# Cross attention with a mixture of experts: a third pair of score banks, and where the next keys are projected

### Which function is being tuned?

```python
def reference(x, ctx_1024, mask, Wq, bq, Wk, bk, Wv, bv, Wo, bo, ...):   # attention's weights, then the experts'
    def xattn(query, key, value, mask, ...):            # x (1, 1024, 128), ctx (1, 6404, 128), H = 16, HD = 8
        q = _split_heads(query @ Wq.T + bq)
        k = _split_heads(key @ Wk.T + bk)
        v = _split_heads(value @ Wv.T + bv)
        scores = jnp.einsum('bhqd,bhkd->bhqk', q, k) / jnp.sqrt(jnp.float32(HD))
        scores = jnp.where(mask[:, None, :, :], jnp.finfo(scores.dtype).min, scores)
        attn = jax.nn.softmax(scores, axis=-1)
        ctx = jnp.einsum('bhqk,bhkd->bhqd', attn, v)
        return merged_heads(ctx) @ Wo.T + bo
    def ffn(x, ...):                                    # 8 experts, F = 512, the 2 most likely of each token
        probs = jax.nn.softmax(jnp.einsum('bsd,ed->bse', x, gate_w), axis=-1)
        topk_probs, topk_idx = jax.lax.top_k(probs, 2)
        ...
    x = x + xattn(_layernorm(x), ctx_1024, ctx_1024, mask, ...)
    x = x + ffn(_layernorm(x), ...)
    return x
```

### What does the change do?

A third pair, banks 6 and 7, takes units 4, 7, 10 and 13 of a tile; the twelve others stay on the first two. A score waits for the exponential that last read its own pair, and the loop's body puts scores five and six units ahead of the value step. Both projections of the tile after next stand together in step 5, behind the exponential of unit 13, since they write bank 6; VectorE splits them in the same step. The next tile's keys are copied in step 5 instead of 7. The values are replaced in two halves: the first eight heads after step 3, the others kept aside in `vkept` and put in place at the tile's end. ScalarE's loop is split in a masked and an open one, as the other engines' are.

```diff
+PAIR_OF = [0, 1, 0, 1, 2, 0, 1, 2, 0, 1, 2, 0, 1, 2, 0, 1]
...
+        vkept = arenaC[:, 1040:1040 + H // 2 * (HD + 1)].rearrange("p (h d) -> p h d", h=H // 2)
...
+        def score_bank(u, masks):
+
+            return 2 * (u % 2) if masks else (0, 2, 6)[PAIR_OF[u % 16]]
...
-            def parts(i):
-                key_parts(i, s["kv"], i + 1, s["kch"])
-                value_parts(i, b6[:, 2 * P:3 * P])
+            def parts(i, copies):
+                kch, kt = s["kch"], b6[:, P:2 * P]
+                dve.wait_ge(s["kv"], i + 1)
+                nc.vector.tensor_scalar(kparts[:, 0, :], kt, qk_col[:, 1:2], None, ALU.add).then_inc(kch, 1)
+                dve.wait_ge(s["kp"], 2 * i + 2)
+                dve.wait_ge(s["vc"], copies)
+                nc.vector.tensor_copy(vnext[:, :, HD:HD + 1], keep[:, :].rearrange("p (h a) -> p h a", h=1).broadcast_to([P, H, 1]))
+                dve.wait_ge(kch, i * 4 + 1)
+                nc.vector.scalar_tensor_tensor(kres[:, 0, :], kt, qk_col[:, 1:2], kparts[:, 0, :], ALU.add, ALU.subtract).then_inc(kch, 1)
+                nc.vector.scalar_tensor_tensor(vnext[:, :, 0:HD], b6[:, 2 * P:3 * P].rearrange("p (h d) -> p h d", d=HD), keep[:, :],
+                                               bvk[:, :].rearrange("p (h d) -> p h d", d=HD), ALU.mult, ALU.add).then_inc(s["vn"], 1)
+                dve.wait_ge(kch, i * 4 + 2)
+                nc.vector.tensor_copy(kparts[:, 1, :], kres[:, 0, :]).then_inc(kch, 1)
+                dve.wait_ge(kch, i * 4 + 3)
+                nc.vector.tensor_tensor(kparts[:, 2, :], kres[:, 0, :], kparts[:, 1, :], ALU.subtract).then_inc(kch, 1)
...
-            def value_copy():
-                nc.vector.tensor_copy(vcur[:, :, 0:HD + 1], vnext[:, :, :]).then_inc(s["vc"], 1)
+            first_half, second_half = slice(0, H // 2), slice(H // 2, H)
+
+            def value_copy(heads):
+                nc.vector.tensor_copy(vcur[:, heads, 0:HD + 1], vnext[:, heads, :]).then_inc(s["vc"], 1)
...
-            value_copy()
+            value_copy(first_half)
+            value_copy(second_half)
             dve.wait_ge(s["k0_ps"], 2)
+            parts(1, 2)
             def tile_sums(i, masks):
                 for k in range(8):
-                    if k == 0:
-                        parts(i + 1)
                     if k == 1 and masks:
                         mask_in_bf16(i + 1)
-                    if k == 7:
+                    if k == 5 and masks:
+                        mask_copy(i + 1)
+                    if k == 5:
                         dve.wait_ge(s["qk"], i * 16 + 33)
                         key_copy(i, s["kr"], s["kc"])
-                    if k >= 1:
-                        add(i, k - 1)
-                    if k == 5 and masks:
-                        mask_copy(i + 1)
-                add(i, 7)
-                dve.wait_ge(s["vn"], i + 2)
-                value_copy()
+                    add(i, k)
+                    if k == 3:
+                        dve.wait_ge(s["vn"], i + 2)
+                        value_copy(first_half)
+                        nc.vector.tensor_copy(vkept[:, :, :], vnext[:, second_half, :]).then_inc(s["vc"], 1)
+                    if k == 5:
+                        parts(i + 2, i * 3 + 4)
+                dve.wait_ge(s["vc"], i * 3 + 4)
+                nc.vector.tensor_copy(vcur[:, second_half, 0:HD + 1], vkept[:, :, :]).then_inc(s["vc"], 1)
...
+            act.wait_ge(s["gen_ready"], 1)
+            partial = act.value_load(plan[0:1, 66:67], min_val=0, max_val=T)
...
-            with act.Fori(0, n) as i:
+
+            def exponentials(i, masks):
                 for u in range(16):
+                    b = score_bank(u, masks)
                     act.wait_ge(s["qk"], i * 16 + u + 18)
                     act.wait_ge(s["pv"], i * 8 + u // 2 + 1)
-                    nc.scalar.activation(probs[u % 8], bank[:, 2 * (u % 2):2 * (u % 2) + 2, :].rearrange("p a b -> p (a b)"),
+                    nc.scalar.activation(probs[u % 8], bank[:, b:b + 2, :].rearrange("p a b -> p (a b)"),
                                          ACT.Exp, scale=SCALE).then_inc(s["ex"], 1)
+            with act.If(partial):
+                with act.Fori(0, partial) as i:
+                    exponentials(i, True)
+            with act.If(n - partial):
+                with act.Fori(partial, n) as i:
+                    exponentials(i, False)
+
+            act.wait_ge(s["ex"], n * 16 + 2)
+            act.sem_inc(s["ex"], 1)
             act.wait_ge(s["pv"], n * 8 + 4)
-            act.sem_inc(s["ex"], 2)
+            act.sem_inc(s["ex"], 1)
...
-                    last = mm(bank[:, 2 * (u % 2) + a, :], keys[rows, g, :], qS[rows, g, cols], start=not hides, stop=True, tile_position=(64 * a, 0))
+                    last = mm(bank[:, score_bank(u, hides) + a, :], keys[rows, g, :], qS[rows, g, cols], start=not hides, stop=True, tile_position=(64 * a, 0))
                 last.then_inc(s["qk"], 1)
             def scores(i, u, ui, tile, hides):
-                pe.wait_ge(s["ex"], i * 16 + ui + 1)
+                before = 2 if hides else next(d for d in range(2, 8) if PAIR_OF[(u - d) % 16] == PAIR_OF[u])
+                pe.wait_ge(s["ex"], i * 16 + ui + 3 - before)
                 if hides:
                     hide(u, tile)
                 products(u, hides)
@@ -1381,8 +1420,8 @@
                 pe.wait_ge(s["ex"], i * 16 + 2 * k + 4)
                 pe.wait_ge(s["ac"], i * 8 + k + 1)
-                if k == 0:
-                    pe.wait_ge(s["vc"], i + 1)
+                if k % 4 == 0:
+                    pe.wait_ge(s["vc"], i * 3 + 1 + k // 4)
...
-            def tile_steps(i, hides):
+            def next_projections(i, hides):
+                pe.wait_ge(s["vn"], i + 2)
+                if not hides:
+                    pe.wait_ge(s["ex"], i * 16 + 16)
+                project(i + 2, s["cb"], s["kv"], True)
+
+            def masked_steps(i):
                 for k in range(8):
                     values(i, k)
-                    if k == 3 and hides:
+                    if k == 3:
                         mask_turn(i + 1)
                     if k == 6:
                         pe.wait_ge(s["kc"], i + 3)
-                        if hides:
-                            pe.wait_ge(s["mc"], i + 2)
-                    scores(i, (2 * k + 4) % 16, 2 * k + 4, i + (k >= 6), hides)
-                    if k == 2:
-                        pe.wait_ge(s["vn"], i + 2)
-                        project_keys(i + 2, s["cb"])
-                    if k == 4:
-                        project_values().then_inc(s["kv"], 1)
-                    scores(i, (2 * k + 5) % 16, 2 * k + 5, i + (k >= 6), hides)
+                        pe.wait_ge(s["mc"], i + 2)
+                    scores(i, (2 * k + 4) % 16, 2 * k + 4, i + (k >= 6), True)
+                    if k == 5:
+                        next_projections(i, True)
+                    scores(i, (2 * k + 5) % 16, 2 * k + 5, i + (k >= 6), True)
+
+            def open_steps(i):
+                for k in range(8):
+                    values(i, k)
+                    scores(i, (2 * k + 5) % 16, 2 * k + 5, i, False)
+                    if k == 5:
+                        next_projections(i, False)
+                        pe.wait_ge(s["kc"], i + 3)
+                    if k == 7:
+                        pe.wait_ge(s["vn"], i + 3)
+                    scores(i, (2 * k + 6) % 16, 2 * k + 6, i, False)
             with pe.If(partial):
                 with pe.Fori(0, partial) as i:
-                    tile_steps(i, True)
+                    masked_steps(i)
             with pe.If(n - partial):
+                pe.wait_ge(s["vn"], partial + 2)
+                products(4, False)
                 with pe.Fori(partial, n) as i:
-                    tile_steps(i, False)
+                    open_steps(i)
             def sums_turn(half):
@@ -1437,7 +1491,7 @@
                 last.then_inc(s["u_ps"], 1)
             pe.wait_ge(s["ac"], n * 8 + 2)
-            pe.wait_ge(s["vc"], n + 1)
+            pe.wait_ge(s["vc"], n * 3 + 2)
```

More of the change, by code:

```diff
@@ L1361, in hide @@
                 for a in range(2):
-                    mm(bank[:, 2 * (u % 2) + a, :], nbig[:, :], maskT[:, bass.ds(tile % 2, 1), cols].rearrange("p a q -> p (a q)"), start=True, stop=False)
+                    mm(bank[:, score_bank(u, True) + a, :], nbig[:, :], maskT[:, bass.ds(tile % 2, 1), cols].rearrange("p a q -> p (a q)"), start=True, stop=False)
             def products(u, hides):
```

### Where does the old version spend its time?

How to read it: one execution, slowest core, us unless ns; L and a number is a source line. 1 busy time by engine, 2 the same in 40 slices (tenths; PEclk the granted TensorE clock), 3 DMA queues, 4 the chain that set the end, 5 groups by cost and what they waited for, 6 DMA issues and landing times.

```text
span 312.6 us, 6449 instructions
## 1 busy us (share of the span) xinstructions
PE 263.4 (84%) x1938; PEld 131.0 (42%) x1941; DVE 176.8 (57%) x431; ACT 229.9 (74%) x366; POOL 80.6 (26%) x137
## 2 busy tenths in 40 slices
PE   2589989999989999989999989896689969999940
PEld 2455645222222222222222222225478858998930
DVE  4799975445454545454545454547796625766723
ACT  4449787999999999999999999972687314545510
POOL 8892013101010101010101010503027836544430
PEclk9999999999999999999999999999999998999995
DMA  7999691101010101010101010189801136111015
GB/s 206 361 399 406 251 208 25 40 4 38 4 36 6 35 7 35 7 34 8 34 8 34 8 33 9 32 304 324 114 13 51 45 80 187 34 36 35 27 44 191
DMA packets 29011, 29.31 MB, mean 94 GB/s; under 512 B 15341, under 2 KB 22913, under 8 KB 28864
## 3 DMA queue, kind: packets, MB, share of 16 engines
q1 hardware_dynamic: 27536, 26.21, 27.8%
q0 software_dynamic: 1456, 2.86, 3.0%
HBM read 21.62 MB, written 7.45 MB: 93 GB/s over the span
## 4 chain that ended last, share of the span: by engine, by line
PE 41%; issue 17%; ACT 14%; DVE 13%; POOL 6%; DMA 4%; DVEq 1%; ACTq 1%; POOLq 0%; SPq 0%
PE bank L1388 13%; ACT w2T L1077 10%; PE bank L1370 7%; POOL xs_dram L497 5%; PE bank L1501 4%; PE bank L1238 3%; PE bank L1509 3%; ACT arenaB L1077 3%; PE bank L1200 2%; DVE arenaB L953 1%; PE bank L1264 1%; DMA x_sb<-in_x_dram 1%; PE bank L1148 1%; DMA arenaA<-ys_dram 1%; DVE arenaB L959 1%
## 5 line engine op out<-in xcount | busy, mean ns | idle before, releaser
L763 DVE TENSOR_TENSOR arenaA<-bank,arenaA 128x512 f32<-128x512 f32 x80 | 55.2, 690 | 80.0 <-PE bank L1388 80.0
L1077 ACT ACTIVATE arenaB<-bank 128x1024 f32<-128x1024 f32 x80 | 77.5, 1021 | 2.5 <-PE bank L1370 0.3
L1077 ACT ACTIVATE w2T<-bank 128x1024 f32<-128x1024 f32 x80 | 76.6, 1030 | 3.2 <-PE bank L1370 2.7
L1370 PE MATMUL bank<-qS,keys 64*128 64x512 bf16 x328 | 63.0, 386 | 10.7 <-ACT w2T L1077 7.6
L1370 PEld LDWEIGHTS bank<-qS,keys 64*128 64x128 bf16 x328 | 15.7, 93 | 98.4 <-ACT w2T L1077 51.3
L1110 ACT ACTIVATE mask_u<-bank,arenaB 128x128 f32<-128x128 f32 x92 | 26.1, 368 | 33.3 <-PE bank L1501 33.3
L1388 PE MATMUL bank<-arenaB,vcur 128*32 128x512 f32 x320 | 42.6, 604 | 2.7 <-DVE vcur L756 2.5
L417 POOL CAST keep<-flags 128x1 f32 x12 | 2.2, 187 | 158.8 <-DVE arenaC L655 138.5
L1388 PE MATMUL bank<-w2T,vcur 128*32 128x512 f32 x320 | 42.6, 605 | 0.0
L1501 PE MATMUL bank<-arenaB 128*128 128x128 f32 x184 | 26.7, 292 | 2.4 <-DVE arenaB L945 2.4
L1501 PEld LDWEIGHTS bank<-arenaB 128*128 128x128 f32 x184 | 23.3, 200 | 5.0 <-DVE arenaB L945 4.8
(11 more groups left out here) (320 smaller groups left out, 340.2 us busy)
## 6 DMA issues: line engine op xcount, KB each, us to landing
mask_u<-in_L_ffn_w_dram SPq DMA_DIRECT2D x2, 2048.0 KB, 10.5
mask_u<-in_mask_BxSxS_bk_dram SPq DMA_DIRECT2D x6, 560.5 KB, 12.6
ctx_sb<-in_ctx_dram SPq DMA_DIRECT2D x3, 768.0 KB, 12.7
qS<-qparts_dram SPq DMA_DIRECT2D x4, 448.0 KB
mask_u<-in_mask_BxSxS_bk_dram SPq DMA_DIRECT2D x6, 240.0 KB, 10.8
keys_in<-kparts_dram SPq DMA_DIRECT2D x40, 32.0 KB
mask_u<-in_mask_BxSxS_bk_dram SPq DMA_DIRECT2D x1, 1121.0 KB, 7.2
qparts_dram<-arenaA SPq DMA_DIRECT2D x2, 512.0 KB, 7.7
```

The lines of the kernel that those rows point to most:

```text
L763: nc.vector.tensor_tensor(a, bank[:, 4 + k % 2, :], a, ALU.add).then_inc(s["ac"], 1)
L1077: nc.scalar.activation(probs[u % 8], bank[:, 2 * (u % 2):2 * (u % 2) + 2, :].rearrange("p a b -> p (a b)"), ACT.Exp, scale=SCALE).then_inc ...
L1370: last = mm(bank[:, 2 * (u % 2) + a, :], keys[rows, g, :], qS[rows, g, cols], start=not hides, stop=True, tile_position=(64 * a, 0))
```

### How long did it take before?

| what | value |
|---|---|
| time, median of 3 | 314.69 us (314.69 to 314.72) |
| profiled execution | 314.32 us, span 312.6 us |
| TensorE (PE) busy | 263.4 us, 84% |
| ScalarE (ACT) busy | 229.9 us, 74% |
| VectorE (DVE) busy | 176.8 us, 57% |
| mean granted clock of TensorE | 0.982 |

### Did it help?

Run time went down by 3.0%.

| | before | after |
|---|---|---|
| median of 6 runs each | 314.69 us (314.17 to 315.49) | 305.19 us (304.19 to 306.41) |
| ratio, 95% interval | | 0.9698 (0.9674 to 0.9722) |
| profiled execution | 314.32 us, span 312.6 us | 304.70 us, span 303.0 us |
| TensorE, ScalarE, VectorE busy | 84%, 74%, 57% | 85%, 74%, 59% |

What follows compares the result with a forecast made beforehand. ScalarE was taken to bound the kernel where the change acts, with TensorE's order delaying its scores. 314.7 us, less 8.1 us saved in the loop, plus 0.7 us at its end, gave 307.3 us, range 305.0 to 310.5.

Steps and rivals of the forecast that it cites:

- scores with a longer lead: In the tile loop: scores only two exponentials ahead delay ScalarE; a third pair for most removes mid-tile waits; tile loses 1.1 us.
- The value copy as a delay of the old kernel: Ahead of each tile's first value product: the copy delays TensorE, 0.24 us plus hand-over; the change removes it there.
- The projections: In the old loop: a projection between two scores delays TensorE; projections take 2 x 0.42 us per tile.
- the new weak spot: At the tile's end: only two pairs serve and projections precede the next tile's first score; 0.1 to 0.4 us lost per tile.
- The end of the loop: After the loop's last exponentials: two more scores stand ahead of the last value product, costing about 0.7 us with hand-overs.
- The sum: Over the loop: 0.85 us saved per tile x 9.5 tiles = 8.1 us, with a period near 14.85 us.
- The slower case: At each tile's end: waiting projections idle ScalarE about 1.5 us; period 16.1 us, about 319 us; slower by over 0.2%: 0.06.

### Why was the prediction right, and where it was wrong?

Forecast were 307.3 us, 305.0 to 310.5, and 0.91 for faster; measured were 305.19 us, 0.2 us above the range's lower end. The kernel became faster because all scores but one per tile now reach ScalarE before it can take them: ScalarE's period per tile fell from 15.70 to 14.74 us, and without the third pair and the lead that it allows, nothing of the gain is left. The direction and this cause were right, one of the other causes named was not one, and the gain in the loop was sized too small.

**The cause: scores with a longer lead. Right.** The prediction held that ScalarE bounds the loop, that its exponentials could start 0.91 us apart, and that a tile loses 1.1 us because scores come too late, one reason being that TensorE is only two exponentials ahead. Counted by their ends, undisturbed exponentials follow each other every (3.77 - 1.02) / 3 = 0.917 us in the kernel before, four taking 3.77 us and one by itself 1.02, so that a tile lost 15.70 - 16 x 0.917 = 1.03 us. With the third pair, fifteen of sixteen keep that pace, and ScalarE is busy for all of the nine tiles' 132.70 us. With the pair and the longer lead taken out of the changed kernel and the rest of the change kept, the kernel took 316.45 us, 1.0039 (1.0021 to 1.0056) of the kernel before; with them it took 305.19 us, 0.9698. On two pairs ScalarE waited 7.4 us for scores in the loop; on three, 0.3 us. How the gain is shared between the pair and the lead was not tried.

**The value copy as a delay of the old kernel. Wrong.** The prediction said that the value copy ahead of each tile's first value product (0.24 us plus hand-over) holds TensorE up. The old kernel with only the values replaced in halves kept its period of 15.69 us and its time (314.02 us, ratio 0.999, 0.997 to 1.0009), although that product no longer waited for the copy at the tile's end. With TensorE's loop also written out for two tiles, the pause vanished where there was no turn, such tiles took 15.36 us, and the kernel 312.07 us. The pause was the loop's turn, the step from its last instruction back to its first. The old trace had a hint: behind the copy in the chain stood 0.23 us in which nothing was waited for, whereas a product that a copy did release, in the changed kernel with one whole copy at the tile's end, began 0.05 us after it (copy from 114.61 us for 0.23, product at 114.89). The hint is no proof: in the changed kernel on two pairs a product began 0.06 us after a copy that the program does not make it wait for (copy from 118.50 us for 0.19, product at 118.75). In the changed kernel itself no pause shows at the turn; that the longer lead hides it fits this and was not tested.

**The copy matters afterwards.** With the lead, the copy becomes the next thing on the path: the changed kernel with all values copied at the tile's end took 308.93 us, with tiles of 14.93 us instead of 14.74. So the halves are worth nothing on the old kernel and some 3 us on the new one, 1.5 of them in one tile, where the copy met a GpSimd addition. The prediction added effects one by one; they depend on each other.

**The projections. Half right.** As a delay of the old kernel they were named and hardly are one: the exponential behind the key projection ended 0.23 us late and the one behind the value projection 0.16, against 0.15 and 0.16 for late ones with no projection ahead of them. As the new weak spot they were right in place and too large in size. Foreseen was a loss of 0.1 to 0.4 us at each tile's end, where only two pairs serve; lost are 0.08 us, all at the next tile's second exponential. (By starts it looks like 3.90 - 3.62 = 0.28 us, but the other 0.2 us is only how far the starts had run ahead of the ends.) The timeline of the changed kernel shows the place:

```profile
123.67 0.48 PE L1302 MATMUL bank<-arenaC,wk_turned 128*128 128x128 f32 x2 [0.20 <-ACT w2T L1106]
...
123.99 0.39 PE L1306 MATMUL bank<-wT,arenaC 128*128 128x128 f32 x2
124.51 0.39 PE L1408 MATMUL bank<-qS,keys 64*128 64x512 bf16 x2
...
124.83 1.06 PE L1427 MATMUL bank<-w2T,vcur 128*32 128x512 f32 x8
125.83 0.90 PE L1408 MATMUL bank<-qS,keys 64*128 64x512 bf16 x4
...
126.26 1.02 ACT L1106 ACTIVATE arenaB<-bank 128x1024 f32<-128x1024 f32 x1
```

The projections wait for the exponential of unit 13, the next tile's first score for that of unit 14, and its second score comes only behind a value product, at 125.83 us. The exponential of that score starts at 126.26 us, as soon as the score is there. Which of these would shorten the tile if moved was not tried.

**The end of the loop. Right.** Two scores ahead of the last value product were put at 0.7 us; the part behind the last exponential grew from 103.28 to 103.91 us.

**The sum. Too small.** 8.1 us were forecast in the loop. The period fell by 0.96 instead of 0.85 us, mainly since the weak spot at the tile's end costs 0.08 us (16 x 0.917 + 0.08 = 14.75), where 0.25 had been reckoned for a period of 14.85 us: 8.66 us over nine tiles. The first four units and the last tile gave 1.17 us, where half a tile's gain, 0.4 us, had been reckoned. That makes 9.83 us in all. A further 0.40 us between the two traces lies ahead of the loop and isn't the change's: in the four other kernels run for this study the loop began between 51.17 and 51.88 us, and earliest in one that has the old set-up.

**The slower case did not come.** It needed ScalarE to be idle for 1.5 us at each tile's end. Nearest to it was the changed kernel on two pairs, where the joint projections left it idle for 0.34 us at each tile's end, and the wait ahead of the fifth unit took 0.38 to 0.42 us more.

### What carries over to other kernels?

When two engines hand one buffer back and forth, compare the instructions of the bounding engine with their undisturbed pace in the same trace, and go by their ends, since one that is issued early starts sooner and lasts longer without ending sooner. Here the pace was 0.917 us; five of a tile's sixteen exponentials fell behind it, the profile printed a wait for only one of them, and one more pair of banks, with the lead that it allows, left a single late one. A releaser named by the trace is a guess where something else ends at nearly the same time; look up in the program what the engine waits for there, and take that wait out by itself. A repair that gives nothing alone may be needed once the main one is made, so judge it again afterwards.

### What did the runs show of the hardware?

Exponentials of 128x1024 elements out of PSUM ended 0.91 to 0.92 us apart wherever their scores were ready, 0.917 us in the mean of a group of four, in the kernel before and in the changed one. One by itself took 1.02 us, and one that was issued early up to 1.17 us, without ending sooner.

A turn of TensorE's loop cost 0.35 us in the old kernel with the values in halves, by five turns fewer, and shows no pause in the changed kernel: scores from 127.66 us for 0.61, the next tile's value products from 128.20. The Trainium skill, "Advanced Engine Details and Errata", section "Control Flow Timing", puts a compare-and-branch at about 108 ns; the pause seen at a turn was 0.26 to 0.27 us, more than one such branch, and what fills the rest is not shown.

With all values copied at the tile's end, VectorE's copy from SBUF to SBUF (128x144, float32) took 0.23 us alone and 1.66 us while GpSimd added two SBUF tensors for 2.35 us; it ended 0.1 us after GpSimd did. In the changed kernel the half copy was stretched from 0.19 to 1.64 us in the same way, at no cost, since that half is needed only four steps later. The Trainium skill, "GPSIMD Engine Reference", section "Key points", says that GpSimd shares its SBUF interfaces with VectorE and names VectorE's two-port mode and two SBUF inputs as what contends. These rows agree that the copy is held up; in which mode it ran they do not show.
